# Matmuls with an unread result in the routing of a mixture-of-experts block

### What does this kernel compute?

```python
x = x + attn_a(layernorm(x))      # x: 4 x 1024 x 128, 16 heads, causal, LoRA weights
x = x + ffn(layernorm(x))
x = x + attn_b(layernorm(x))      # 16 heads, causal, keys and values from a latent
x = x + ffn(layernorm(x))

def ffn(x):                       # N = 4096 tokens, D = 128, FF = 512, E = 8, TOP_K = 2
    logits = xf @ router_w.T
    top_vals, top_idx = jax.lax.top_k(logits, TOP_K)
    gate = softmax(top_vals)
    comb = zeros((N, E)).at[arange(N)[:, None], top_idx].add(gate)
    for e in range(E):
        h = gelu(xf @ w1[e].T)
        out = out + comb[:, e:e + 1] * (h @ w2[e].T)
```

### What does the change do?

A helper on TensorE's queue makes n bf16 matmuls of the identity (128x128) with 512 columns of a constant tile, into a PSUM tile of their own that nobody reads. It is called with n = 28 behind the two counts, and with n = 1 ahead of each step of the inverse but the first, before the waits of that step. Both routings do this. The matmuls wait for no semaphore and raise none.

```diff
         inverse_parts = ps("inverse", [P, 2, XTILES])
+        unread = ps("unread", [P, CH])
...
         @block.tensor
         def _(pe):
+            def keep_busy(n):
+
+                for _ in range(n):
+                    nc.tensor.matmul(unread[:], k["ident_bf"][:], k["count_steps"][:, 0:CH // STEP, :],
+                                     start=True, stop=True)
+
             pe.wait_ge(hot_done, 1)
             nc.tensor.matmul(before[:], k["earlier"][:], hot[:], start=True, stop=True).then_inc(counted, 1)
             nc.tensor.matmul(total[:], k["all_ones"][:], hot[:], start=True, stop=True).then_inc(counted, 1)
+            keep_busy(28)
             for m in range(PAIRS // STEP):
-
+                if m:
+                    keep_busy(1)
                 pe.wait_ge(rows_hot, m + 1)
```

### What does the profiler show before the change?

How to read it: one execution, slowest core, us unless ns; L and a number is a source line. 1 busy time by engine, 2 the same in 40 slices (tenths; PEclk the granted TensorE clock), 3 DMA queues, 4 the chain that set the end, 5 groups by cost and what they waited for, 6 DMA issues and landing times. The chain is left out here.

```text
span 1651.5 us, 40328 instructions
## 1 busy us (share of the span) xinstructions
PE 1369.8 (83%) x12204; PEld 755.3 (46%) x12205; DVE 1093.5 (66%) x2445; ACT 866.6 (52%) x1382; POOL 706.2 (43%) x1348
## 2 busy tenths in 40 slices
PE   3658999999998657989566899999999967699982
PEld 2323334334342637878523243433433326488771
DVE  5757898989983872222176798899989837522223
ACT  2416777777777013333244377777777741233333
POOL 6611223222232526777575122322323325377774
PEclk9758999999999558999868699999999985599996
DMA  4952222222224201111359222221222142011116
GB/s 125 316 189 105 73 66 66 68 65 71 69 63 105 68 20 44 51 49 52 78 178 316 88 73 69 64 73 59 77 63 69 43 110 76 14 51 52 50 51 166
DMA packets 146064, 143.87 MB, mean 87 GB/s; under 512 B 21136, under 2 KB 130896, under 8 KB 145744
## 3 DMA queue, kind: packets, MB, share of 16 engines
q1 hardware_dynamic: 134576, 122.71, 24.0%
q0 software_dynamic: 9216, 18.89, 3.9%
q10 hardware_dynamic: 2208, 1.51, 0.3%
HBM read 71.47 MB, written 70.78 MB: 86 GB/s over the span
## 5 line engine op out<-in xcount | busy, mean ns | idle before, releaser
L424 DVE TENSOR_REDUCE ways<-ab_ring 128x2 f32<-128x512 f32 (+2 forms) x558 | 351.6, 685 | 43.5 <-PE ab_ring L373 25.4
L424 DVE TENSOR_REDUCE ways<-aa_ring 128x2 f32<-128x512 f32 (+2 forms) x540 | 340.6, 685 | 57.9 <-PE aa_ring L373 33.2
L893 ACT ACTIVATE aa_prob<-aa_st 128x1024 f32<-128x1024 f32 (+3 forms) x384 | 294.8, 808 | 84.9 <-PE aa_st L938 80.3
L893 ACT ACTIVATE ab_prob<-ab_st 128x1024 f32<-128x1024 f32 (+3 forms) x384 | 294.8, 808 | 80.7 <-PE ab_st L938 76.0
L855 POOL TENSOR_SCALAR_AFFINE_SELECT aa_prob<-aa_prob 128x512 f32<-128x512 f32 x128 | 81.2, 634 | 306.2 <-ACT aa_prob L893 306.2
L855 POOL TENSOR_SCALAR_AFFINE_SELECT ab_prob<-ab_prob 128x512 f32<-128x512 f32 x128 | 81.2, 634 | 280.2 <-ACT ab_prob L893 280.2
L956 PE MATMUL aa_pv<-aa_prob,v 128*32 128x512 f32 (+3 forms) x1536 | 159.0, 503 | 1.4 <-POOL aa_prob L855 0.9
L956 PE MATMUL ab_pv<-ab_prob,v 128*32 128x512 f32 (+3 forms) x1536 | 158.5, 501 | 1.4 <-POOL ab_prob L855 0.9
L934 PE MATMUL aa_st<-qL,kL 48*128 48x512 bf16 (+3 forms) x768 | 133.9, 333 | 19.9 <-DMA qS<-aa_mrow 13.5
L934 PE MATMUL ab_st<-qL,kL 48*128 48x512 bf16 (+3 forms) x768 | 133.7, 331 | 6.4 <-ACT ab_mrow L877 4.1
L938 PE MATMUL aa_st<-qS,kS 48*128 48x512 bf16 (+3 forms) x768 | 132.4, 329 | 0.0
(11 more groups left out here) (342 smaller groups left out, 2451.7 us busy)
## 6 DMA issues: line engine op xcount, KB each, us to landing
qL<-qL_parts SPq DMA_DIRECT2D x124, 96.0 KB
kL<-kL_parts SPq DMA_DIRECT2D x124, 96.0 KB
attention_rows<-aa_oT SPq DMA_DIRECT2D x32, 256.0 KB, 2.0
attention_rows<-ab_oT SPq DMA_DIRECT2D x32, 256.0 KB, 2.1
qS<-qS_parts SPq DMA_DIRECT2D x124, 48.0 KB
kS<-kS_parts SPq DMA_DIRECT2D x124, 48.0 KB
w<-in_w SPq DMA_DIRECT2D x2, 2048.0 KB, 12.2
xnT<-attention_rows SPq DMA_DIRECT2D x8, 512.0 KB, 6.6
```

The lines of the kernel that those rows point to most:

```text
L424: self.nc.vector.tensor_reduce(dst, src, AX.X, ALU.max).then_inc(free, 1)
L893: nc.scalar.activation(prob[u % PBUF][:, ROWG * x:ROWG * (x + 1), 0:n], st[bank][:, :, 0:n], ACT.Exp, scale=SCALE).then_inc(st_free, 1)
```

### How long did it take before?

| | |
|---|---|
| time, median of 3 runs | 1659.04 us (1656.41 to 1661.37) |
| the profiled execution: its time | 1653.24 us |
| the profiled execution: its span | 1651.5 us |
| TensorE matmul busy | 1369.8 us (83%) |
| VectorE busy | 1093.5 us (66%) |
| ScalarE busy | 866.6 us (52%) |
| GpSimd busy | 706.2 us (43%) |
| mean granted TensorE clock | 0.888 of full speed |

### Faster or slower?

Change in run time: +0.35%.

The changed kernel takes 1665.21 us (median of 20 runs), the kernel before 1658.53 us (median of 20). The ratio is 1.0035, 95% interval 1.0021 to 1.0049: slower by 3.5 to 8 us. One run of the changed kernel (6471.5 us) and one of the kernel before (1714.12 us) lie far above all others of their kernel and are left out of the ratio as slow.

A forecast was written before the change was run, and what follows sets the result against it. It took TensorE's inverse matmuls at half clock as the limit; VectorE's 6.1 us of waits less 1.2 gave 4.9 us a route, 9.8 for two, hence 1650 us, range 1645 to 1661.

The forecast's parts named there:

- a group of eight inverse matmuls then takes about 1.06 us: Inverse at full clock: eight matmuls take about 1.06 us, less than VectorE's 1.5 us or so a step; VectorE sets the pace.
- the promised 4.9 us a route: Routing: of VectorE's 6.1 us of waits, 1.2 is given back to stretched one-hot writes, leaving a gain of 4.9 us.
- 7.5 to 9 were forecast: Behind the counts: the 28 raise the clock 3 to 6 us in, last 7.5 to 9 us, end within the idle 10.46.
- the weak step: Inverse: the full clock must hold through it, though dense inverse matmuls had not raised the clock before; no separate size given.
- The way to the other side: Routing: clock stays at or drops early to half; 28 end 1.5 us late, seven cost 3; 1668 us; 0.12 on slower.
- a drop midway: Inverse: if the clock falls back to half partway through, the change comes out about even.
- The experts: Experts after routing: they gain nothing, since TensorE still idles over 5 us for the gather and the clock fell there before.

### Why was the prediction wrong?

The prediction was 1650 us with 0.70 on faster; the kernel became slower, by a ratio of 1.0035 (1.0021 to 1.0049).

**The main cause of the slowdown: the seven single products stand on the critical path.** During the inverse (the 64 matmuls that turn the slots into a row list, eight to a step) TensorE sets the pace and works without a gap, so each product of 512 columns between two steps delays the tail by 0.41 us; seven make 2.85 us a route, 5.7 us in two. Shown by doing the parts alone: with the 28 products and no singles the kernel takes 0.9996 of the time before (0.9977 to 1.0015) and each route 28.1 us as before; with the singles and no 28, 1.0025 (1.0005 to 1.0045) and each route 30.9 us, as in the changed kernel.

**The step that failed: "a group of eight inverse matmuls then takes about 1.06 us" at full clock.** The forecast gain rested on it: TensorE would be quicker than VectorE in the steps, VectorE would no longer wait for it, and the single products would fall into idle time. I saw 265 ns a matmul at a granted clock of 0.50 and halved it. But the clock does not set those 265 ns. With 44 products in front of the inverse the clock was 1.00 for the inverse's first 6 us, and eight matmuls still took 2.08 us. Matmuls of the same shape on constant operands gave the reason: when the 144 streamed columns are read 16 bytes apart, a matmul starts every 0.26 us at 0.50 and every 0.26 us at 1.00; when they lie packed, every 0.12 us and every 0.06 us. Strided weights alone cost nothing that shows. With the columns packed in the kernel itself and the weights still strided, 16 inverse matmuls took 2.11 us at 0.50. So the promised 4.9 us a route could not come at either clock, and the singles could not find idle time to hide in. Whether those 4.9 us (6.1 of VectorE's waits, less 1.2 given back) were the right price of a quick inverse was never tested: no run had short inverse matmuls and unslowed writers. The row of the kernel before (64 matmuls of 144 columns in 16.94 us) had the warning in it: 144 columns at 1.2 GHz are 0.12 us of streaming, worked out, and the matmuls started 0.265 us apart though dense.

The Trainium skill bears on this on its page "SBUF — State Buffer", in the section "Door 1: The DMA port swizzle": SBUF has 16-byte lines, and "each access that crosses to a new line pays a penalty"; it gives eight bf16 elements, which is 16 bytes, as how far one can stride for free. The trace agrees with the penalty for the streamed operand (0.26 against 0.06 us), but at a stride of exactly eight elements, so that the stride is not free there; and it shows no such cost for the weights (8 matmuls within 0.68 us against 0.66). No run here tried another stride, so that it is the line which counts is the page's account and not shown.

**The clock: right that it rises, wrong that it lasts, and neither mattered.** It rose some 3 us into the 28 in the first route and 5 us in the second; they took 7.70 and 8.73 us (7.5 to 9 were forecast) and ended inside the idle stretch, as forecast. It then fell, in the changed kernel: in the first route during the 2.99 us without work, in the second 1.2 us into the inverse. With 44 products in front, and no idle stretch, it fell 6.2 and 5.8 us into the inverse while TensorE was fully busy. I had named the holding of the clock the weak step; it was weak, but a clock that held would have brought nothing either, except a single at 0.21 instead of 0.41 us.

The page "TensorE: Matmul & The Clock Gate" of the Trainium skill, in "What's actually happening", has the clock return to its low level when TensorE idles. Read as a rule for the profile's busy share, a kernel that leaves no gap should stay at full clock; with 44 products it fell at 608.8 us, within a stretch that the profile shows as fully busy (1.00 us of 1 in each row from 607 to 610), so the measurement decides, and a busy engine by the profile is not enough.

**The way to the other side was named, with its size too large.** I gave 4.5 us a route, 1668 us in all, if the clock stayed at half or fell early: 1.5 for the 28 ending late and 3.0 for the seven. The seven measured 2.85. The 28 did not end late, because the clock had risen within them. I also wrote that a drop midway gives about even; with the clock at full for the inverse's first 6 us the routes still took 31.3 and 30.9 us, against 28.1 before.

**The experts were right:** they gained nothing. Their first transpose starts 5.58 us behind the tail's start (627.27 less 621.69), before 5.65, and at a clock of 0.50 in both.

What stays open: why the clock falls under the inverse while TensorE is busy, and why the kernel before holds 0.50 through all 17 us of it. The runs show that it does, not what decides it.

### What carries over to other kernels?

Before paying for TensorE's clock, compare the start-to-start time of the matmuls that are to be quicker with their columns over the clock: 0.265 us for 144 columns at 1.2 GHz said that something else set the pace. Look for the stride of the streamed operand first; reading it 16 bytes apart cost a factor of two at half clock and four at full clock, but having the other engines write it packed, by stride, cost more here than it gave (a ratio of 1.0113). A product that keeps TensorE busy is free only where TensorE waits: 28 in an idle stretch cost nothing, seven in the gapless inverse cost 5.7 us, and the same seven cost nothing once TensorE waited there.

### What did the runs show of the hardware?

- A bf16 matmul of 128 weights and 144 columns starts every 0.06 us at 1.00 and every 0.12 us at 0.50 with packed operands, and every 0.26 us at both with columns 16 bytes apart. Weights 16 bytes apart with packed columns: about 0.06 us at 1.00, and 16 within 2.11 us at 0.50.
- Writing 576 bf16 elements a partition so that neighbours land 288 bytes apart took ScalarE 2838 ns against 776 side by side, GpSimd 4570 against 1528 (3158 in another run) and VectorE 2626 against 448 (medians of the first route).
- In the four inverses that began at a granted clock of 1.00 with no idle time before them, the clock fell to 0.50 after 5.8 to 6.2 us of the strided matmuls, with TensorE busy all the time.
